# A message-passing layer on one core: loads for two supers in one transfer, three tiles of each twenty supers fetched row by row, and a relu moved from ScalarE to VectorE

### What does this kernel compute?

```python
def _mlp(h, W, b, gamma, beta):
    h = relu(h @ W + b)
    mu, var = mean(h, axis=0), mean(square(h - mu), axis=0)
    return gamma * (h - mu) * rsqrt(var + 1e-5) + beta

node_feat = _mlp(x, W_node, ...)
edge_feat = _mlp(edge_attr, W_edge, ...)                    # 4 -> 96 channels
message = concatenate([x[src], x[dst], edge_feat], axis=1)  # 412500 x 288
message = _mlp(message, W_msg, ...)
agg = segment_sum(message, dst, num_segments=12500)
out = layernorm(x + agg + node_feat)
```

### What does the change do?

- `FT` goes from 2 to 3: three tiles of each 20 supers are fetched row by row. SyncE fetches 168 rows (8 or 12 in a step, 17 steps), ScalarE 216 (12 in a step, 18 steps), where each fetched 128 in 16 steps of 8.
- The edge attributes (`eaS`) and the rows for the one-hot matrix (`dlB`) get four slots instead of two, and one transfer loads two supers. The first node of four ring supers is read into registers at once.
- The spilled supers stand at steps 2, 3, 12 and 13 instead of 1, 6, 11 and 16, and one transfer brings back two.
- The relu of z is written by VectorE, after `oht`, instead of ScalarE.
- To make room, small tiles share the memory of others, with two waits on stores of `tabA` ahead of the edge statistics.

```diff
-SPILLED = (1, 6, 11, 16)
+SPILLED = (2, 3, 12, 13)
-FT = 2
-ROW_SPLIT = (0, 64, P)
+FT = 3
+ROW_SPLIT = (0, 56, P)
-ROWS = ((8, 8, 8, 8, 8, 8, 8, 8, 8, 8, 8, 8, 8, 8, 8, 8),
-        (8, 8, 8, 8, 8, 8, 8, 8, 8, 8, 8, 8, 8, 8, 8, 8))
+ROWS = ((12, 8, 12, 8, 12, 8, 12, 8, 12, 8, 12, 8, 12, 8, 12, 8, 8),
+        (12, 12, 12, 12, 12, 12, 12, 12, 12, 12, 12, 12, 12, 12, 12, 12, 12, 12))
...
+        def pair_at(i, m):
+
+            return (4 + m) // 2 % 2, PER // 4 * i + (4 + m) // 4 + 1, (4 + m) % 4
...
+            def load_ea(s, at, n=2):
+                half, _, slot = at
+                sp.dma_start(eaS[0:KS, slot:slot + n, :].rearrange("r b n -> r (b n)"), attrs(s * SE, n * SE))\
+                    .then_inc(ea_in[half], 16)
...
-                sp.dma_start(Gs[:, :], spill[bass.ds(s, 1), :, :].rearrange("o p n -> (o p) n")).then_inc(gs_in, 16)
+                sp.dma_start(Gs[:, :, :], spill[bass.ds(s, 2), :, :].rearrange("s p n -> p s n")).then_inc(gs_in, 16)
...
-                    sp.wait_ge(z_done, n - 1)
-                    load_ea(s, b)
-                    sp.wait_ge(oht_done, n - 1)
-                    load_dl(s, b)
+                    if u % 2 == 0:
+                        sp.wait_ge(z_done, n - 2)
+                        load_ea(s, pair_at(i, u))
+                        sp.wait_ge(oht_done, n - 2)
+                        load_dl(s, pair_at(i, u))
                     sp.wait_ge(hmm_done, n - 1)
-                    load_bw(s, b)
-                    if spilled_step(u + 1):
+                    if not spilled_step(u) and ring_step(u) % 4 == 0:
+                        group = firsts(s)
+                    load_bw(s, b, None if spilled_step(u) else group[ring_step(u) % 4])
+                    if spilled_step(u + 1) and u % 2:
                         sp.wait_ge(hpre_done, n - 2)
                         load_spilled(super_at(i, u + 1))
                     fetch_rows(sp, 0, mybir.EngineType.SP, i, u)
...
-                        relz(n + 1, 1 - b)
                         act.wait_ge(scat_done, n - 1)
                         relh(n, b, not spilled_step(u))
...
+            def relz(s, b):
+                dve.wait_ge(z_done, s + 1)
+                dve.tensor_scalar(rE[0:C, b, :], ps[0:C, 0:2, :].rearrange("c b n -> c (b n)"), 0.0, None, ALU.max)\
+                    .then_inc(relz_done, 1)
...
-                        oht(n + 1, 1 - b, turn_at(i, u + 1))
+                        oht(1 - b, pair_at(i, u + 1))
+                        relz(n + 1, 1 - b)
```

More of the change, by code:

```diff
@@ L97, in gnn_kernel @@
         G = sb("G", [P, RS, TS * C])
-        Gs = sb("Gs", [P, TS * C])
+        Gs = sb("Gs", [P, 2, TS * C])
         pidx = sb("pidx", [1, P], I32)
@@ L109, in gnn_kernel @@
         Hpre = sb("Hpre", [P, 2, TS * C])
-        eaS = sb("eaS", [KZ, 2, SE], BF16)
-        dlB = sb("dlB", [KB, 2, SE], BF16)
+        eaS = sb("eaS", [KZ, 4, SE], BF16)
+        dlB = sb("dlB", [KB, 4, SE], BF16)
         Bw = sb("Bw", [KB, 2, C], BF16)
@@ L115, in gnn_kernel @@
         idx = sb("idx", [P, 2], I32)
-        base = sb("base", [1, NS + 1], I32)
+        base = sb("base", [1, NS + 2], I32)[0:1, 1:NS + 2]
         ident = sb("ident", [P, P])
@@ L134, in gnn_kernel @@
         col = sb("col", [C, 16])
-        rw = sb("rw", [C1, 9, C])
-        sumR = sb("sumR", [C, NCH])
-        sumQ = sb("sumQ", [C, NCH])
+        rw = rO[0:C1, 3, SE - 9 * C:SE].rearrange("c (k n) -> c k n", k=9)
+        assert 3 * SE + SE - 9 * C >= NT + TS
+        sumR, sumQ = Hpre[0:C, 0, 0:NCH], Hpre[0:C, 1, 0:NCH]
         nsR = sb("nsR", [C, NQS])
@@ L498, in _, with load_dl, firsts, load_bw @@
                 sp.wait_ge(spilled[b], 16 * (NE // RS))
[L501 to L509, removed]
+            dloc_flat = dloc_rows.rearrange("(o s) n -> o (s n)", o=1)
+            def load_ea(s, at, n=2):
+                half, _, slot = at
+                sp.dma_start(eaS[0:KS, slot:slot + n, :].rearrange("r b n -> r (b n)"), attrs(s * SE, n * SE))\
+                    .then_inc(ea_in[half], 16)
+            def load_dl(s, at, n=2):
+                half, _, slot = at
+                sp.dma_start(dlB[:, slot:slot + n, :].rearrange("w b n -> w (b n)"),
+                             dloc_flat[0:1, bass.ds(s * SE, n * SE)].to_broadcast([KB, n * SE])).then_inc(dl_in[half], 16)
+            def firsts(s):
+                _, values = nc.values_load_multi_w_load_instructions(
+                    base[0:1, bass.ds(s, 4)], engines=[mybir.EngineType.SP], min_val=0, max_val=N,
+                    skip_runtime_bounds_check_because="dst holds numbers of nodes, N in the padding")
+                return values
+            def load_bw(s, b, first=None):
+                if first is None:
+                    first = sp.value_load(base[0:1, bass.ds(s, 1)], min_val=0, max_val=N)
                 sp.dma_start(Bw[:, b, :], tabB[bass.ds(first * 3, KB), :]).then_inc(bw_in[b], 16)
             def load_spilled(s):
-                sp.dma_start(Gs[:, :], spill[bass.ds(s, 1), :, :].rearrange("o p n -> (o p) n")).then_inc(gs_in, 16)
+                sp.dma_start(Gs[:, :, :], spill[bass.ds(s, 2), :, :].rearrange("s p n -> p s n")).then_inc(gs_in, 16)
             sp.wait_ge(ea_zero_set, 2)
@@ L520, in _ @@
                 sp.wait_ge(b_out[k], 16 * len(range(k, QB, 3)))
+            load_ea(NE, pair_at(0, -3), 1)
+            load_dl(NE, pair_at(0, -3), 1)
+            load_ea(NE + 1, pair_at(0, -2))
+            load_dl(NE + 1, pair_at(0, -2))
             for n in range(3):
[L522 to L527, removed]
                 if n == 2:
@@ L546, in _ @@
                     fetch_rows(sp, 0, mybir.EngineType.SP, i, u)
[L548 to L551, removed]
+            sp.wait_ge(z_done, NS - 2)
+            load_ea(NS, pair_at(NIT, 0), 1)
+            sp.wait_ge(oht_done, NS - 2)
+            load_dl(NS, pair_at(NIT, 0), 1)
             sp.wait_ge(flag_done, 1)
@@ L578, in _ @@
                 sp.wait_ge(y_out[k], 16 * (QT + (k == 0)))
-            sp.wait_ge(ea_in[1], 16 * turn_at(NIT, 0))
-            sp.wait_ge(dl_in[1], 16 * turn_at(NIT, 0))
+            sp.wait_ge(ea_in[0], 16 * pair_at(NIT, 0)[1])
+            sp.wait_ge(dl_in[0], 16 * pair_at(NIT, 0)[1])
         @block.gpsimd
@@ L719, in _ @@
                 load_attrs(k)
+            for b in range(4):
+                act.wait_ge(a_out[b], 16 * (QT + (b == 0)))
             for c in range(NCH):
@@ L730, in _ @@
             act.activation(col[:, 6:7], col[:, 5:6], ACT.Sqrt, bias=epsc[0:C, :]).then_inc(sd_done, 1)
[L733 to L736, removed]
             def relh(s, b, ring=True):
@@ L745, in _ @@
             act.wait_ge(st_sq, NCH)
-            relz(0, 0)
-            relz(1, 1)
             relh(0, 0)
             act.wait_ge(hmm_done, 1)
-            relz(2, 0)
             relh(1, 1)
             act.wait_ge(hmm_done, 2)
-            relz(3, 1)
             act.wait_ge(scat_done, 1)
@@ L899, in _, with zmm, xt_tiles @@
             pe.matmul(ps[C:C1, 2, 0:C], col[:, 1:2], w3[:, :], start=True, stop=True).then_inc(const_done, 1)
-            def zmm(s, b, n):
-                pe.wait_ge(ea_in[b], n * 16)
+            def zmm(at):
+                half, n, slot = at
+                pe.wait_ge(ea_in[half], n * 16)
                 for k in range(2):
-                    last = pe.matmul(ps[0:C, k, :], weS[:, :], eaS[:, b, 512 * k:512 * k + 512],
+                    last = pe.matmul(ps[0:C, k, :], weS[:, :], eaS[:, slot, 512 * k:512 * k + 512],
                                      start=True, stop=True)
                 last.then_inc(z_done, 1)
-            def xt_tiles():
+            def xt_tiles(g):
                 for t in range(TS):
-                    last = pe.matmul(ps[0:C, t // 4, (t % 4) * P:(t % 4 + 1) * P], Gs[:, t * C:(t + 1) * C], ident[:, :],
+                    last = pe.matmul(ps[0:C, t // 4, (t % 4) * P:(t % 4 + 1) * P], Gs[:, g, t * C:(t + 1) * C], ident[:, :],
                                      start=True, stop=True)
@@ L938, in _ @@
             pe.wait_ge(ones_set, 2)
-            zmm(0, 0, 1)
+            zmm(pair_at(0, -3))
             pe.wait_ge(relz_done, 1)
-            zmm(1, 1, 1)
+            zmm(pair_at(0, -2))
             hmm(0, 0, 1)
             pe.wait_ge(relz_done, 2)
-            zmm(2, 0, 2)
+            zmm(pair_at(0, -1))
             hmm(1, 1, 1)
@@ L947, in _ @@
             pe.wait_ge(relz_done, 3)
-            zmm(3, 1, 2)
+            zmm(pair_at(0, 0))
             pe.wait_ge(hpre_done, 1)
@@ L957, in _ @@
                         if raw_u:
-                            pe.wait_ge(gs_in, 16 * (super_at(i, u) + 1))
-                            xt_tiles()
+                            pe.wait_ge(gs_in, 16 * (2 * i + SPILLED.index(u) // 2 + 1))
+                            xt_tiles(u % 2)
                             pe.wait_ge(sadd_done, 2 * n - 4)
@@ L962, in _ @@
                             pe.wait_ge(xt_copied, super_at(i, u) + 1)
```

(35 more changed lines are left out.)

### What does the profiler show before the change?

How to read it: one execution, slowest core, us unless ns; L and a number is a source line. 1 busy time by engine, 2 the same in 40 slices (tenths; PEclk the granted TensorE clock), 3 DMA queues, 4 the chain that set the end, 5 groups by cost and what they waited for, 6 DMA issues and landing times.

```text
span 4076.2 us, 80154 instructions
## 1 busy us (share of the span) xinstructions
PE 3225.1 (79%) x18852; PEld 2716.0 (67%) x18852; DVE 1805.6 (44%) x3397; ACT 1282.1 (31%) x1874; POOL 3033.8 (74%) x3237
## 2 busy tenths in 40 slices
PE   6788888178888878788787888877788777778787
PEld 5452222078887777777777777877777777777776
DVE  3769999233343333333333333333333333333335
ACT  0638998122222222222222222222222222222224
POOL 7777777777777777777777777777777777777774
PEclk9999999988888787787877877778877888887876
DMA  7855555334344344343433434444343444443432
GB/s 219 301 152 145 143 142 143 110 92 99 88 104 100 88 97 99 89 97 90 96 95 93 97 93 97 97 94 97 93 96 90 96 96 94 97 93 96 96 92 63
DMA packets 296579, 444.10 MB, mean 109 GB/s; under 512 B 139682, under 2 KB 149212, under 8 KB 291844
## 3 DMA queue, kind: packets, MB, share of 16 engines
q1 hardware_dynamic: 181805, 250.37, 20.9%
q0 software_dynamic: 101664, 156.36, 19.7%
q10 hardware_dynamic: 12652, 32.64, 3.1%
HBM read 379.74 MB, written 59.30 MB: 108 GB/s over the span
## 4 chain that ended last, share of the span: by engine, by line
POOL 61%; issue 23%; PE 6%; SPq 4%; DMA 2%; DVE 1%; ACTq 1%; ACT 1%; DVEq 0%; POOLq 0%
POOL G L606 61%; PE ps L922 2%; SPq L361 1%; PE ps L933 1%; DMA G<-tabA,idx_all 1%; ACTq L361 1%; PE ps L842 1%; DMA eaS<-pieces 1%; SPq L399 1%; DVE Hpre L1172 1%; PE ps L906 1%; PE ps L1000 0%; SPq L356 0%; PE ps L925 0%; PE ps L924 0%
## 5 line engine op out<-in xcount | busy, mean ns | idle before, releaser
L606 POOL DMA_INDIRECT G<-tabA,idx_all x3113 | 2937.2, 944 | 970.0 <-issue 964.8
L922 PEld LDWEIGHTS ps<-w3p,rO 97*128 97x128 f32 x6448 | 1233.0, 231 | 73.3 <-issue 21.7
L922 PE MATMUL ps<-w3p,rO 97*128 97x96 f32 x6448 | 1264.5, 334 | 0.0
L933 PE MATMUL ps<-HXb 128*97 128x137 f32 x6448 | 1116.3, 341 | 181.1 <-DVE gacc L1199 160.2
L933 PEld LDWEIGHTS ps<-HXb 128*97 128x97 f32 x6448 | 1029.9, 210 | 204.6 <-DVE gacc L1199 181.4
L1172 DVE TENSOR_TENSOR Hpre<-ps,G 128x768 f32<-128x768 f32 x303 | 290.2, 958 | 1424.5 <-DMA G<-tabA,idx_all 1162.8
L735 ACT ACTIVATE rO<-ps 96x1024 f32<-96x1024 f32 x404 | 411.2, 1018 | 1167.0 <-issue 851.2
L742 ACT ACTIVATE HXb<-Hpre 128x768 f32<-128x768 f32 x403 | 341.1, 846 | 1312.1 <-DVE Hpre L1172 1083.9
L925 PE MATMUL ps<-Bw,rO 120*128 120x96 bf16 x3224 | 743.5, 231 | 0.0
L906 PE MATMUL ps<-eaS,weS 96*96 96x512 bf16 x808 | 291.1, 447 | 501.1 <-DMA eaS<-pieces 300.2
L1159 DVE TENSOR_TENSOR rO<-dlB,ps 120x1024 bf16<-120x1024 bf16 x404 | 491.0, 1215 | 155.9 <-DMA dlB<-dloc_rows 155.7
(11 more groups left out here) (134 smaller groups left out, 1076.4 us busy)
## 6 DMA issues: line engine op xcount, KB each, us to landing
dlB<-dloc_rows SPq DMA_DIRECT2D x404, 240.0 KB
G<-tabA,idx_all POOLq DMA_INDIRECT x3113
GX<-tabA ACTq DMA_DIRECT2D x2560, 0.4 KB
GX<-tabA SPq DMA_DIRECT2D x2560, 0.4 KB
spill<-G SPq DMA_DIRECT2D x80, 384.0 KB, 3.6
Gs<-spill SPq DMA_DIRECT2D x80, 384.0 KB
room<-pieces ACTq DMA_DIRECT2D x101, 288.0 KB
eaS<-pieces SPq DMA_DIRECT2D x404, 72.0 KB
```

Source lines behind the costliest of these rows:

```text
L606: pool.indirect_dma_start(G[:, s % RS, t * C:(t + 1) * C], None, table, bass.IndirectOffsetOnAxis(ap=idx_all[:, s * TS + t:s * TS + t + 1] ...
L922: pe.matmul(o, rE[:, b, t * P:(t + 1) * P], w3p[:, :], start=True, stop=False)
L933: last = pe.matmul(ps[0:C1, 6 + b, 0:HX], HXb[:, b, t, 0:C1], HXb[:, b, t, :], start=(t == 0), stop=(t == TS - 1))
```

### How long did it take before?

| | |
|---|---|
| time, median of 3 runs | 4080.35 us (4079.96 to 4081.14) |
| the profiled execution, its own time / span | 4078.59 / 4076.2 us |
| GpSimd busy | 3033.8 us (74%) |
| TensorE matmul / weight load busy | 3225.1 (79%) / 2716.0 us (67%) |
| VectorE / ScalarE busy | 1805.6 (44%) / 1282.1 us (31%) |
| granted TensorE clock, mean of the span | 0.84 |

### What was predicted before the run?

The prediction took GpSimd's stream of indirect gathers as the bound: 20 fewer gathers at 1.255 us take 25 us off, other work fits beside that path, and 1 or 2 us are allowed at the end, giving 4056 us, range 4049 to 4067.

### Did it help?

Change in run time: +4.3%.

The kernel became slower: 4260.74 us median (4244.72 to 4263.02, 4 runs) against 4080.72 us, a ratio of 1.0433 (95% interval 1.0407 to 1.0459). The prediction was 4056 us.

A forecast was written before the change was run, and what follows sets the result against it.

The forecast's parts named there:

- The gathers: GpSimd's indirect gathers: 125 instead of 126 an iteration, 20 iterations, 20 x 1.255 us = 25 us off the end.
- both fit: SyncE's queue at 149 us against 156 us of gathers an iteration, and ScalarE's 216 rows at 85 us, stay within the gathers.
- VectorE's load: VectorE gets the relu of z, about 1.2 us, going from about 3.1 to 4.3 us a super where gathers allow 7.8.
- the spilled supers in pairs: Two spilled supers in a row put the consumer some 12 us behind; six ring supers catch up; 1 or 2 us at the end.
- The way to the other side: Longer queues and VectorE's longer order stretch a step to 8.2 us, 164 us an iteration, about 4210 us; chance of slower 0.08.

### Why was the prediction wrong?

**Main cause: twelve rows stand in SyncE's queue between TensorE's release and the load that TensorE needs next.** The kernel after took 4260.74 us. With only the order of SyncE's rows changed, eight in the odd steps and twelve in the even ones instead of the reverse, and all else of the change in place, it took 4053.43 us. With fourteen in the odd steps and six in the even ones it took 4527.46 us. In the kernel after, one load of edge attributes serves two steps, and the chain from one such load to the next was 15.9 us: 4.0 to land, 5.3 on TensorE, 1.5 for the destination rows and the registers, 4.8 for twelve rows, 0.3 between them. An iteration of 20 steps has seven of these loops, an eighth with a wait of VectorE in it (23.7 us on the mean), and two more without twelve rows. Together they took 164.1 us, against 156 us for the iteration's gathers.

**The gathers were priced rightly.** The prediction took 20 gathers at 1.255 us, 25 us, off the end. With SyncE's rows reordered the kernel gained 25 us on before (4078.38 us in the same series), and in the profiled runs its last gather started at 3972.78 us instead of 3993.93, 21 us earlier.

**The step that failed: "both fit".** The prediction added up how long SyncE's queue would be busy in an iteration, 149 us at most against 156 us of gathers, and took that for the test. The queue was not short of time: from 1200 to 4100 us of the kernel after it stood waiting for TensorE at two lines (total us, times, longest):

```profile
SPq L526 <- PE ps L934: 379.0, 128, 7.2
SPq L525 <- PE ps L934: 269.3, 53, 11.8
```

What counted was what lies in the queue after such a wait and ahead of the next load. The rows there are on the consumer's loop; the rows of the even step, behind the load, go out while the load lands and TensorE works. The number of rows is the same for twelve and eight, eight and twelve, and fourteen and six, and the times were 4260.74, 4053.43 and 4527.46 us.

**VectorE's load was priced by its work alone.** The prediction put the relu at about 1.2 us (it takes 1.214) and VectorE at 4.3 of 7.8 us a super. It did not see that the longer loop waits at most of its jumps back: 6.1 to 7.5 us in ten of 17, with no releaser in the profile. With some 80 of VectorE's 363 instructions taken out of the loop (the sums added at a fixed place) the wait was gone and the kernel took 4123.8 us, 137 us less than after. With the relu back on ScalarE (325 instructions) the wait was gone too. The instruction queue moved 465 packets in the kernel after and 378 and 379 in these two, and in the 8 us ahead of VectorE's first sum of an iteration 55 packets started over the 17 jumps, against 7 and 17. So the wait is one for code, as far as these runs tell. The Trainium skill, "Runtime: NRT & Kernel Launch", section "Instruction fetch mechanics", says that a taken branch "whose target isn't in the current 2-page window forces a DMA fetch of the target page before execution can continue". The packets at the jump agree with that. The same section of the Trainium skill puts the instruction memory of most engines at 32 KiB, or 512 instructions. A loop of 363 is shorter than that and waited all the same; on which pages the loop's ends lie was not measured. Size alone did not decide here: the main loop waited with 363 instructions and not with 325 or 282, but the other loop, that of the first two iterations, waited at its one jump back before the change too (3.83 us with 321 instructions), and with the fixed window (5.33 us with 280).

**Both causes lengthen the same iteration, and the first is enough to lose the gain.** With SyncE's rows reordered a wait of VectorE of up to 8.6 us was still there, but the iteration with it, 153.0 us, was shorter than its gathers, and GpSimd waited only 5.5 us for slots of the ring. With the wait alone removed, the kernel stayed 1.27% slower than before: the first two iterations had cost 61 us more than before (390.0 for 329.0), and an iteration of 157.1 us could not win them back from gathers that need 156. Its last gather started at 3976.01 us, and the end came 146.5 us after that, for 82.3 us before the change.

**A term that was too small: the spilled supers in pairs.** The prediction allowed 1 or 2 us at the end for two spilled supers in a row. The first two iterations, in which TensorE also transposes these rows, came out 67 us longer in the kernel after and 48 us longer with SyncE's rows reordered; the loads around the pairs were 29 to 43 us apart instead of 16. ScalarE's copy of the transposed rows stands behind ScalarE's own twelve fetched rows there, and TensorE waited 19.6 us for it where it waited 4.3 before. No run put the spilled supers apart again, so the rest stays open.

**The way to the other side that was named came in time, not in mechanism.** The prediction gave as its strongest rival that longer queues and VectorE's longer order stretch a step to 8.2 us, with about 4210 us. The step became 164.13 / 20 = 8.2 us. The agreement is in part luck, as no loop was worked out for it: the queue was as long in the kernel that took 4053.43 us, and VectorE lost its time to the wait at the jump and not to its work. The 50 us that are missing are largely the first two iterations. The rival got a chance of 0.08, and the sums of busy time that spoke against it could not see either wait.

**The relu on VectorE as work is not the cause.** With it on VectorE and SyncE's rows reordered the kernel took 4053.43 us; with it back on ScalarE and the rows as changed, 4187.68 us. What it brought was instructions: with it gone, VectorE's long wait went.

### What carries over to other kernels?

An in-order queue that both waits for an engine and feeds it is part of that engine's loop. Follow the loop once around, from the release through everything that is issued ahead of the next load to its landing, and compare that with the step; here the queue's busy time did not show it. What only has to be done sometime belongs behind the load, where the queue would wait anyway. When instructions are moved into a loop, count the loop's instructions too, and look at the first operation after the jump back.

### What was not expected of the hardware?

- VectorE waited 6.1 to 7.5 us at ten of 17 jumps back of a loop of 363 instructions, shown as "issue" with no releaser, where the loop of 325 before the change showed at most 0.9 us.
- The cost of a row in the loop was more than its issue of 0.39 us. Reading 14 indices into registers took 1.44 us and 12 took 1.01, and with fourteen rows for twelve the whole came to 0.9 us for each row added (14.1 us an iteration, eight loops with two more rows each).
- A load of twice the size took no longer to issue: 0.84 us for the pair of edge attributes against 0.83 for one super.
- TensorE's granted clock, a mean over stretches at either of its levels (1.2 and 2.4 GHz), was 0.80 from 2000 to 3000 us before, 0.76 after and 0.82 with the rows reordered. The matmuls of the message part took 355 ns after, and 334 before and with the rows reordered. TensorE's waits for the loads of edge attributes do not explain it by their length: from 1200 to 4100 us they were 178.5 us before, 491.8 after and 398.5 with the rows reordered, where the clock was highest.
